# Second sequence's join computed with features on partitions, its forward half taken in unit four, its norm factor applied after the attention product

### Which function is being tuned?

```python
x = x + ga * attn(layernorm(x) * (1 + ca) + sa)         # x: (16, 256, 256) float32
x = x + gb * ffn(layernorm(x) * (1 + cb) + sb)

def attn(x):
    h = gelu(x @ w_in.T + b_in)
    fwd = mamba(h, fm)                                  # conv, scan over 256 tokens, 512 x 16 states
    bwd = flip(mamba(flip(h), bm))                      # each ends in  (y * silu(z)) @ out_w.T
    r = layernorm(fwd + bwd + h, ln_g, ln_b)            # over the 256 features of a token
    return r @ w_out.T + b_out

def ffn(x):                                             # x: (2 * 256 tokens a core, 256)
    gate = softmax of the two largest of 8 expert logits
    contrib = segment_sum((x[:, cols] * vals(gate)).T, rows)      # 2048 entries of a sparse matrix
    return x @ W.T + contrib.T
```

### What does the change do?

For sequence 1 the join is made with features on partitions, in two halves. The forward half and h0 are summed in `forward_join` at step 58 and copied to SBUF; after step 63 only the backward half is left, in `backward_join`, and VectorE adds the two. `centre_columns` takes the mean off the output weights beforehand (steps 22 to 29), and `centre` does so for h0, so that the joined rows have mean zero. Their squares are summed over the partitions by small matmuls, and the factor 1/std is applied only in `residual`, behind the attention product; `scale_attention` has put the norm's scale and the gate into `w_out`, and shift and bias, as one row, into `x_res`. The dense product of sequence 0's last part moves to step 56, into SBUF, and `final` adds it. The table of steps is changed throughout (only part of it is shown), and `BY_VECTOR` has three steps in place of four.

```diff
-BACK_AT = dict(join=(10, 10), stats=(11, 12), factors=(12, 13), norm=(13, 14), turn=(11, 13), affine=(14, 15), attention=(13, 14), residual=(15, 15), factors2=(17, 17), norm2=(18, 19), turn2=(17, 18), affine2=(18, 19), cut=19, rest=19, cut2=23, rest2=22, logits=(20, 20), gates=22, gap=27, share=27, gates2=30, pick=24, copy_pick=25, turn_gate=31, copy_gate=39, value=32, product=33)
-BY_VECTOR = (21, 41, 45, 55)
+BACK_AT = dict(join=(10, 10), stats=(11, 12), factors=(12, 13), norm=(13, 14), turn=(11, 13), affine=(14, 14), attention=(13, 15), residual=(15, 15), factors2=(17, 17), norm2=(18, 19), turn2=(17, 18), affine2=(18, 19), cut=19, rest=19, cut2=22, rest2=22, logits=(20, 21), gates=22, gap=26, share=26, gates2=29, pick=24, copy_pick=25, turn_gate=31, copy_gate=37, value=32, product=34)
+BY_VECTOR = (21, 37, 57)
...
+SECOND_AT = dict(centre=22, const=52, copy_const=53, dense=56, copy_dense=57, fore=58, copy_fore=59)
+CUTS_AHEAD = (3, 3)
...
-    uses += [(f"{n}_{t}", m) for n in ("join", "turn_r0", "attention", "turn_r1", "logits") for t in tiles]
+    uses += [(f"{n}_{t}", m) for n in ("backward", "attention", "turn_r1", "logits") for t in tiles]
...
                 if which:
-                    was_read(pool, f"join_{t}", m)
+                    was_read(pool, f"attention_{t}" if m else f"join_{t}", m)
                 elif m:
                     pool.wait_ge(r_normed, TT * (m - 1) + t + 1)
+                    pool.tensor_tensor(r_rstd[t][:], r_var[t][:, 0, :], minus_half[:, 0:1], ALU.pow).then_inc(r_factors, 2)
+                    return
...
-                for g in (range(4), range(4, 6))[t]:
-                    cut_products(0, g)
                 finish_factors(m, 0, t)
-            for g in range(6, PAIRS):
+            for g in range(CUTS_AHEAD[1], PAIRS):
...
+            def centre_columns(i):
+                d, j = i // JB, i % JB
+                if i == 0:
+                    act.wait_ge(out_w_loaded, 16 * 4)
+                act.activation(scratch[:], out_w_sb[:, d, j, :], ACT.Copy, scale=-1.0 / D,
+                               accum_out=column_mean[:, d, j:j + 1]).then_inc(columns_summed, 1)
+                act.wait_ge(columns_summed, i + 1)
+                act.activation(out_w_sb[:, d, j, :], out_w_sb[:, d, j, :], ACT.Identity,
+                               bias=column_mean[:, d, j:j + 1]).then_inc(out_w_centred, 1)
+            def copy_second(s):
+                m = N_SEQ - 1
+                if s == SECOND_AT["copy_const"]:
+                    made(act, "const", m)
+                    act.activation(attention_row[:], bank("const", m)[:, 0:D], ACT.Copy).then_inc(bank_read_act, 1)
+                if s == SECOND_AT["copy_dense"]:
+                    made(act, "dense", 0)
+                    act.activation(dense[:], bank("dense", 0).rearrange("p (t f) -> p t f", f=D), ACT.Copy)\
+                        .then_inc(bank_read_act, 1)
+                if s == SECOND_AT["copy_fore"]:
+                    made(act, "fore", m)
+                    act.activation(fore[:], halves("fore", m), ACT.Copy).then_inc(bank_read_act, 1)
...
-            for which in range(2):
-                for t in range(TT):
-                    normalise(m, which, t)
-                for t in range(TT):
-                    affine(m, which, t)
+            for t in range(TT):
+                normalise(m, 1, t)
+            for t in range(TT):
+                affine(m, 1, t)
...
+            def part_of_join(d, f, dst):
+                for j in range(JB):
+                    last = pe.matmul(dst, out_w_sb[:, d, j, f * P:(f + 1) * P], y_t[d][:, j, :], start=(j == 0),
+                                     stop=(d == BWD and j == JB - 1), skip_group_check=True)
+                return last
+            def forward_join():
+                m = N_SEQ - 1
+                bank_free(pe, "fore", m)
+                pe.wait_ge(centre_made, 2)
+                pe.wait_ge(y_done, 4 * m + 2)
+                for f in range(FB):
+                    part_of_join(FWD, f, halves("fore", m)[:, f, :])
+                    for g in range(FB):
+                        last = pe.matmul(halves("fore", m)[:, f, :], centre[:, int(g != f)], h0_t[m][:, g, :],
+                                         start=False, stop=(g == FB - 1), skip_group_check=True)
+                last.then_inc(bank_made, 1)
+            def backward_join(f):
+                m = N_SEQ - 1
+                bank_free(pe, f"backward_{f}", m)
+                pe.wait_ge(y_done, 4 * (m + 1))
+                part_of_join(BWD, f, tile_bank("backward", m, f)[:, 0:T]).then_inc(bank_made, 1)
+            def sum_squares():
+                m = N_SEQ - 1
+                for f in range(FB):
+                    pe.wait_ge(squares_made, f + 1)
+                for t in range(TT):
+                    for f in range(FB):
+                        last = pe.matmul(y_ps[:, 0, 2 * t:2 * t + 2], squares[:, f, t * P:(t + 1) * P],
+                                         ones_col[:, 0:1].broadcast_to([P, 2]), start=(f == 0), stop=(f == FB - 1))
+                last.then_inc(squares_summed, 1)
+            def second_attention(t):
+                m = N_SEQ - 1
+                bank_free(pe, f"attention_{t}", m)
+                pe.wait_ge(w_out_scaled, 1)
+                for f in range(FB):
+                    was_read(pe, f"backward_{f}", m)
+                    last = pe.matmul(tile_bank("attention", m, t)[:, 0:D], r_t[:, f, t * P:(t + 1) * P], w_out_sb[:, f, :],
+                                     start=(f == 0), stop=(f == FB - 1))
+                last.then_inc(bank_made, 1)
+            def attention_row_sum():
+                m = N_SEQ - 1
+                bank_free(pe, "const", m)
+                dst = bank("const", m)[:, 0:D]
+                for f in range(FB):
+                    pe.matmul(dst, small[:, LB + f:LB + f + 1].broadcast_to([P, P]), w_out_sb[:, f, :], start=(f == 0),
+                              stop=False)
+                pe.matmul(dst, ones[:], b_out_sb[:], start=False, stop=True).then_inc(bank_made, 1)
+            def first_dense():
+                bank_free(pe, "dense", 0)
+                was_read(pe, f"turn_r1_{TT - 1}", 0)
+                for t in range(TT):
+                    for f in range(FB):
+                        last = pe.matmul(bank("dense", 0)[:, t * D:(t + 1) * D], h2_t[0][:, f, t * P:(t + 1) * P],
+                                         w_ffn_sb[:, f, :], start=(f == 0), stop=(f == FB - 1))
+                last.then_inc(bank_made, 1)
...
+                if s == SECOND_AT["const"]:
+                    attention_row_sum()
+                if s == SECOND_AT["dense"]:
+                    first_dense()
+                if s == SECOND_AT["fore"]:
+                    forward_join()
...
+            for f in range(FB):
+                backward_join(f)
+            ffn_out(0, 0, 0, 4)
+            sum_squares()
             for t in range(TT):
-                join(m, t)
-            ffn_dense(0, 0)
-            ffn_out(0, 0, 0, 8)
-            for t in range(TT):
-                turn_r(m, 0, t)
-            ffn_out(0, 0, 8, NCH)
-            for t in range(TT):
-                attention_out(m, t)
-            ffn_dense(0, 1)
-            ffn_out(0, 1, 0, 4)
+                second_attention(t)
+            ffn_out(0, 0, 4, NCH)
             for t in range(TT):
                 turn_r(m, 1, t)
-                ffn_out(0, 1, 4 + 4 * t, 8 + 4 * t)
+                ffn_out(0, 1, 6 * t, 6 + 6 * t)
             for t in range(TT):
                 logits(m, t)
             ffn_out(0, 1, 12, NCH)
...
             def residual(m, t):
                 made(dve, f"attention_{t}", m)
+                if m:
+                    dve.wait_ge(r_factors, 2 * back_count(m, 0, t))
+                    dve.scalar_tensor_tensor(out=x1[m][:, t, :], in0=tile_bank("attention", m, t)[:, 0:D],
+                                             scalar=r_rstd[t][:], in1=x_res[:, t, :], op0=ALU.mult, op1=ALU.add)\
+                        .then_inc(bank_read_dve, 1)
+                    was_read(dve, f"attention_{t}", m)
+                    return
                 dve.wait_ge(res_loaded, 32 * (m + 1))
                 src = tile_bank("attention", m, t)[:, 0:D]
                 chain(dve.tensor_tensor(src, src, gates_bc[:, 0, :], ALU.mult))
                 dve.tensor_tensor(x1[m][:, t, :], src, x_res[:, t, :], ALU.add).then_inc(bank_read_dve, 1)
                 was_read(dve, f"attention_{t}", m)
+            def scale_attention():
+                m = N_SEQ - 1
+                was_read(dve, "const", m)
+                dve.wait_ge(res_loaded, 32 * (m + 1))
+                chain(dve.tensor_tensor(attention_row[:], attention_row[:], gates_bc[:, 0, :], ALU.mult))
+                for f in range(FB):
+                    last = dve.scalar_tensor_tensor(out=w_out_sb[:, f, :], in0=w_out_sb[:, f, :],
```

(85 more changed lines are left out.)

### What does the profiler show before the change?

One profiled execution on the slowest core, in us unless ns is written; L12 is line 12 of the kernel. 1 busy time (PEld: TensorE's weight loads), 2 busy tenths in 40 slices (PEclk: granted clock), 3 DMA queues, 4 the chain that ended last, 5 costly groups with the idle time before them and its releaser, 6 DMA issues.

```text
span 328.5 us, 4547 instructions; the slowest of 8 cores (325.3 to 328.5 us)
## 1 busy us (share of the span) xinstructions
PE 286.3 (87%) x1539; PEld 233.0 (71%) x1539; DVE 273.0 (83%) x330; ACT 225.9 (69%) x518; POOL 268.5 (82%) x174
## 2 busy tenths in 40 slices
PE   8899688599977889998779999698999889899895
PEld 7776427488764777875667887587878678687674
DVE  1488796989999999999969999999999878246573
ACT  5477649897787986959798577887388327445670
POOL 4691599999999999999999999999999909610263
PEclk9999959899998999999999999987999999999999
DMA  6974980303124042111304152130340000000100
GB/s 163 307 232 67 253 255 14 131 0 132 35 95 128 0 130 68 64 73 58 129 0 130 16 179 58 71 129 1 131 113 0 2 0 2 0 0 2 49 3 32
DMA packets 10194, 26.70 MB, mean 81 GB/s; under 512 B 1205, under 2 KB 3640, under 8 KB 10042
## 3 DMA queue, kind: packets, MB, share of 16 engines
q1 hardware_dynamic: 10166, 26.41, 26.4%
q10 hardware_dynamic: 4, 0.00, 0.0%
HBM read 25.75 MB, written 0.66 MB: 80 GB/s over the span
## 4 chain that ended last, share of the span: by engine, by line
DVE 25%; PE 23%; ACT 18%; POOL 17%; issue 13%; DMA 3%; DVEq 0%; POOLq 0%; ACTq 0%
DVE decay_ps L1505 11%; POOL h L596 10%; ACT decay_ps L851 7%; DVE h L1505 6%; POOL h L608 5%; PE decay_ps L1271 4%; PE work_ps L1187 3%; PE y_ps L1173 3%; DMA bc_all<-bc_scratch 2%; DVE xi L1489 2%; ACT L737 2%; PE decay_ps L1322 2%; PE work_ps L1233 2%; DVE h L1518 2%; ACT dt L822 1%
## 5 line engine op out<-in xcount | busy, mean ns | idle before, releaser
L596 POOL TENSOR_TENSOR h<-u,bc_all 128x1024 f32<-128x1024 f32 x63 | 147.5, 2361 | 11.3 <-DVE h L1718 10.8
L1173 PE MATMUL y_ps<-h,ident 128*128 128x256 f32 x512 | 124.8, 393 | 7.5 <-POOL h L608 4.8
L1173 PEld LDWEIGHTS y_ps<-h,ident 128*128 128x128 f32 x512 | 97.8, 197 | 23.3 <-POOL h L608 6.5
L851 ACT ACTIVATE decay_ps<-dt,neg_a 128x255 f32<-128x255 f32 x256 | 105.7, 459 | 3.0 <-DVE h L1505 3.0
L1505 DVE TENSOR_TENSOR_SCAN decay_ps<-decay_ps,h 128x1024 f32<-128x1024 f32 x36 | 82.2, 2282 | 4.0 <-ACT decay_ps L851 3.9
L1505 DVE TENSOR_TENSOR_SCAN h<-decay_ps,h 128x1024 f32<-128x1024 f32 x28 | 63.9, 2281 | 3.0 <-ACT decay_ps L851 2.9
L608 POOL TENSOR_TENSOR h<-h,bc_all 128x1024 f32<-128x1024 f32 x28 | 66.2, 2369 | 0.0
L1518 DVE TENSOR_TENSOR h<-decay_ps,bc_all 128x1024 f32<-128x1024 f32 x36 | 44.1, 1225 | 2.4
L640 POOL TENSOR_TENSOR h<-first_picked,h 128x512 bf16<-128x512 f32 x8 | 11.1, 1404 | 27.5 <-ACT h L913 27.5
L849 ACT ACTIVATE decay_ps<-zeros 128x4 f32<-128x4 f32 x40 | 6.9, 174 | 37.8 <-DVE h L1518 37.7
L1104 PE MATMUL work_ps<-h_t,in_w_sb 128*128 128x256 f32 x112 | 26.1, 382 | 3.0 <-ACT dt L822 1.7
(11 more groups left out here) (190 smaller groups left out, 380.0 us busy)
## 6 DMA issues: line engine op xcount, KB each, us to landing
bc_all<-bc_scratch SPq DMA_DIRECT2D x32, 512.0 KB, 4.5
in_w_sb<-in_w_dram SPq DMA_DIRECT2D x4, 512.0 KB, 12.2
h<-wmod_dram SPq DMA_DIRECT2D x1, 1024.0 KB, 14.3
out_w_sb<-out_w_dram SPq DMA_DIRECT2D x1, 1024.0 KB
xproj_sb<-xproj_dram SPq DMA_DIRECT2D x1, 640.0 KB, 11.7
x_buf<-x_dram SPq DMA_DIRECT2D x2, 256.0 KB, 6.8
h<-wmod_dram SPq DMA_DIRECT2D x1, 512.0 KB, 6.6
dt_w_sb<-dt_w_dram SPq DMA_DIRECT2D x1, 512.0 KB, 12.1
```

What stands on the lines that cost most here:

```text
L596: pool.tensor_tensor(states(s), u[d][:, j:j + 1, :].broadcast_to([P, SQ, T]), b_all[:, q % 2], ALU.mult).then_inc(w_done, 1)
L851: last = act.activation(decay_ps[:, k % 2, i, lo:hi], dt[d][:, j, lo:hi], ACT.Exp, scale=neg_a[:, d, j, SQ * q + i:SQ * q + i + 1])
L1173: last = pe.matmul(y_ps[:, j, :], ident[:], states(s)[:, i, :], start=False, stop=(q == NQ - 1 and i == SQ - 1), skip_group_check=True)
```

### How fast was the old version?

| | us |
|---|---|
| median of three executions | 330.69 |
| the profiled execution | 330.32 |
| its span on the slowest core | 328.5 |
| busy: TensorE / VectorE / GpSimd / ScalarE | 286.3 / 273.0 / 268.5 / 225.9 |

### What was expected?

Bounds: TensorE, almost without pause in unit four from step 58, and the 24.6 us chain from last gated y to second norm's output. 330.7 + 4 - 4.6, about 330, a little more won: 329.7 us, range 325.5 to 333.5.

### Faster or slower?

The edit cost 1.0% of the run time.

The changed kernel takes 333.77 us (median of 17 executions) against 330.13 us for the kernel before (17 executions): the ratio is 1.0102, with a 95% interval from 1.0084 to 1.0121. It is slower by 1.0%, 3.6 us. The executions of the changed kernel spread more, from 331.31 to 335.15 us, than those before, most of which lie between 329.6 and 331.4 us.

The account below looks back on a forecast made before the run.

Parts of the forecast that it names:

- TensorE runs almost without a pause there, so the added matmuls come out as about 4 us: Unit four from step 58: 12 forward-join and four dense-product matmuls added, waits take up about 3 us, gated y about 4 later.
- as even: GpSimd's one product more costs it 2.37 us and frees 1.23 us of VectorE; no net cost, GpSimd being ahead.
- a little more to win: Other moved steps in the table: a small gain beyond the sum of about 330 us, given no size.
- The tail saves 4.6 us: Last gated y to second norm's affine: 24.6 us before, about 20 after, with GpSimd's cuts of sequence 0's products in the chain.
- The strongest way to the other side: GpSimd's extra product and wait for late sums fully on the path, 3 us more: 333.5 us; slower by over 1%: 0.20.

### Why was the prediction wrong?

The forecast was 329.7 us, in a range of 325.5 to 333.5, on the sum of a tail shorter by 4.6 us and a last gated y later by about 4 us. Measured were 333.77 us, a tail shorter by 3.9 us and a gated y later by 7.2 us.

**The main cause of the slower time.** The change takes matmuls out of the tail and puts them into the end of unit four, where TensorE has little pause, and there they cost what the shorter tail gives back. With only the same TensorE time put into the kernel before (32 matmuls of zeros at steps 56 and 58, 6.9 us), the stretch from the start of step 56 to the last gated y took 41.2 us against 36.8, and the kernel 334.58 us against 330.2. The changed kernel took 41.1 us for it. These 4.4 us eat the 3.9 us of the tail. What makes it slower beyond that is that TensorE began step 56 already 2.8 us late. A run shows one source of it: with the new tables of steps alone, one product more on GpSimd among them, the kernel before took 332.51 us against 329.98.

**"TensorE runs almost without a pause there, so the added matmuls come out as about 4 us" was right.** Of the 6.9 us, 2.5 were taken up by waits, and 4.4 were measured.

**The step that failed: GpSimd's extra product was taken "as even", and the other moved steps as "a little more to win".** With the tables alone GpSimd's line was 0.5 us ahead until the extra product (2.3 us) and 1.8 us behind after it, and the last gated y came 1.8 us late: the product stood on the path, and the other moved steps won 0.5 us. The reason given was that GpSimd runs a step or two ahead. The chain of waits of the kernel before doesn't bear that out; it runs through GpSimd up to the last five sums:

```profile
244.23 2.38 POOL h L596
246.62 2.32 POOL h L608
248.93 2.31 POOL h L596
...
255.99 2.37 POOL h L608
258.39 1.99 PE y_ps L1173 x8
```

In the changed kernel TensorE has no gap from the start of step 56 to the last sum, so there GpSimd's lateness counts only by how late it lets TensorE begin that step. With the extra product given back to VectorE, TensorE began it 1.2 us earlier, but then waited 1.8 us for ScalarE's copy of the dense product, and the kernel took 334.36 us.

**The new work ahead of step 56 was in no term.** With the tables alone TensorE began step 56 0.7 us late, in the changed kernel 2.8 us. The 2.1 us between them were not isolated. Candidates are the centring of the output weights (16 passes of ScalarE), the product of the constant row at step 52 (1.6 us of TensorE) and its copy. Part of it is no more than the spread from one execution to the next: two kernels that equal the changed one up to step 58 began step 56 at 197.9 and 198.1 us, against its 199.4, and the cores of the changed kernel's own profile lie between 197.8 and 201.0 us. For this reason the run without the centring (332.7 us, step 56 begun at 198.6 us) settles nothing. That the centring can be dear is shown: moved ten steps later, it made the kernel take 339.91 us, with GpSimd waiting 7.7 us for sums.

**"The tail saves 4.6 us" was right in mechanism and 0.7 us too large.** The time from the last gated y to the end of the second norm's affine fell from 24.64 to 20.71 us, and the chain did go over to the cuts of sequence 0's products on GpSimd. The second norm's factors were forecast at about 16 us behind the gated y and began at 15.7. On the way there two misses nearly cancel: the cuts took 11.0 us and not 12, and the variance and its two powers held GpSimd for 3.3 us and not 2 (1.8 us of waiting and 1.5 us for the powers). What was too small was the last stretch, from the factors to the end of the affine: about 4 us were forecast, and it took 5.0. In the variance's path VectorE's squares are stretched:

```profile
280.05 0.93 DVE L1700 TENSOR_TENSOR late<-r_t 128x256 f32<-128x256 f32 x1
```

The two scaling passes over `w_out`, the same operation twice, show why. GpSimd's last product ends at 266.67 us, just before the second starts:

```profile
264.13 2.54 POOL L629 TENSOR_TENSOR h<-h,bc_all 128x1024 f32<-128x1024 f32 x1
264.49 2.46 DVE L1683 SCALAR_TENSOR_TENSOR w_out_sb<-w_out_sb,small,late 128x256 f32<-128x256 f32 x1
266.87 0.47 DVE L1683 SCALAR_TENSOR_TENSOR w_out_sb<-w_out_sb,small,late 128x256 f32<-128x256 f32 x1
```

The first took 2.46 us and ended 0.3 us behind the product, the second 0.47 us; the squares, too, ended 0.3 us behind one of GpSimd's cuts (280.97 against 280.69 us). The trace agrees with the Trainium skill, "SBUF — State Buffer", section "SBUF: two separate sides": a VectorE operation with two SBUF inputs and a GpSimd operation that reads SBUF take turns at one pair of ports, and whoever comes second waits for the other's whole instruction.

ScalarE's work of the change also stands in a list ahead of the decays. Its copy of the forward half shows it, in the changed kernel:

```profile
248.53 0.60 ACT L848 ACTIVATE fore<-work_ps 128x512 f32<-128x512 f32 x1 [2.41 <-PE work_ps L1259]
```

```profile
252.12 2.30 DVE L1627 TENSOR_TENSOR_SCAN decay_ps<-decay_ps,h 128x1024 f32<-128x1024 f32 x1 [2.10 <-ACT decay_ps L900]
```

ScalarE stands 2.41 us for the matmuls, the next decays come late, and VectorE's scan stands 2.10 us. TensorE's line shows no gap from it, so here it costs nothing by itself. The order is what the Trainium skill, "TensorE: Matmul & The Clock Gate", section "Architectural detail: the array is 16× 32×32, not 1× 128×128", leads one to expect: ScalarE's and VectorE's queues are strictly first in, first out.

**The strongest way to the other side was named, and a good part of it came true.** 333.5 us was given for GpSimd's extra product and its wait for late sums standing fully on the path (the forecast's own sum plus 3 us is 333.1). The extra product did stand on the path with the tables alone, and the wait for sums at steps 25 to 29 was 2.4 us against 0.5 in the changed kernel's profile. That the time comes out so near, 333.77 us, is luck in part: with TensorE's line full from step 56 on, some of GpSimd's lateness is hidden, and work that the forecast didn't count is in the measured time.

**What the prediction did not see: a second bound just under the first.** With 3.5 us of the forward half's matmuls left out, the changed kernel still took 334.02 us, because TensorE then waited 2.65 us for VectorE, which was at the scaling of `w_out` and `x_res` behind its last scan, and because on six of eight cores TensorE's granted clock was 0.50 for some 3.4 us behind that wait, which cost up to 1.7 us more. With the scaling left out too, it took 329.64 us. In the changed kernel this second bound hardly shows: VectorE's first product starts at 267.98 us, and the value matmuls that need its bank start at 268.95 us, with no gap in TensorE's line.

### What carries over to other kernels?

Before work is moved out of a tail into the stage ahead, read that stage's own line of the engine that gets it: if its instructions stand back to back up to the stage's end, the work is moved and not hidden, and only what the slack there takes up (here 2.5 of 6.9 us) is won. Before one more operation on an engine is called even, follow the chain of waits: if it runs through that engine, the operation costs its whole time. Price the helpers too (centring, copies, scaling): each stands in some engine's ordered list ahead of work that others wait for. When taking work off the busiest engine changes nothing, look for the wait that is new in its line before giving the theory up; two bounds of the same length hide each other, and only both removed together show it. And before a difference of 1 us between two profiles is given a cause, compare profiles of kernels that are equal up to that place.

### What did the runs show that was not expected?

- Sixteen short ScalarE passes had no cost that could be told from the spread between executions at steps 22 to 29, and cost 6 us more at steps 32 to 39.
- After a wait of 2.65 us TensorE's granted clock was 0.50 for some 3.4 us on six of eight cores, and a sum of states took up to 3.54 us in place of 1.89; the two cores whose clock stayed had their gated y 1.2 to 1.7 us sooner after the first pick.
- Four VectorE passes over 256 and 512 columns took 4.9 us beside GpSimd's last products (260.29 to 265.23 us in the run with the short forward half); of the two that are alike, one took 2.46 us and one 0.47 us in the changed kernel.
- The part of the kernel between the second norm and the end took 34.1 us in both kernels, although the changed one has two more VectorE additions there.
